# Six Toeplitz groups ahead of the second normalisation's transposes, in six PSUM banks

**Profile.** The page is one execution under the profiler, slowest core; times in us unless marked ns, Lnnn a source line. Parts: engine busy times, 40 slices in busy tenths (PEclk is TensorE's granted clock), DMA queues, the critical chain, the costliest instruction groups (busy, mean ns, idle before and its releaser), DMA issues.

```text
span 677.5 us, 13874 instructions; the slowest of 8 cores (670.1 to 677.5 us)
## 1 busy us (share of the span) xinstructions
PE 618.7 (91%) x4848; PEld 590.9 (87%) x4848; DVE 461.2 (68%) x1010; ACT 451.3 (67%) x977; POOL 409.0 (60%) x469
## 2 busy tenths in 40 slices
PE   2728898999889999999899999999899999899898
PEld 2328798899879999999889999899889999899887
DVE  8831466678855577678775577678775577688775
ACT  8406776588747666678766766588866666388453
POOL 1220599556366599656375699466375699466354
PEclk9959999999989999999999999999999999999999
DMA  7946700100077510100087600100086200000023
GB/s 200 237 104 120 174 1 1 49 26 2 8 215 215 181 49 1 50 26 1 1 250 215 201 1 1 50 25 2 11 260 216 94 1 1 1 1 2 1 109 138
DMA packets 40252, 54.93 MB, mean 81 GB/s; under 512 B 17766, under 2 KB 29760, under 8 KB 39728
## 3 DMA queue, kind: packets, MB, share of 16 engines
q1 hardware_dynamic: 40064, 51.16, 26.4%
q10 hardware_dynamic: 120, 2.89, 1.8%
HBM read 37.11 MB, written 16.93 MB: 80 GB/s over the span
## 4 chain that ended last, share of the span: by engine, by line
PE 72%; DVE 8%; POOL 6%; DMA 6%; SPq 3%; issue 3%; ACT 1%; DVEq 0%; POOLq 0%; ACTq 0%
PE ps L955 13%; PE ps L872 6%; PE ps L874 6%; PE ps L873 6%; PE ps L787 6%; POOL x L515 5%; PE ps L829 4%; PE ps L834 4%; PE ps L850 4%; PE ps L830 4%; PE ps L831 4%; PE ps L930 4%; PE ps L889 3%; PE ps L893 3%; PE ps L815 3%
## 5 line engine op out<-in xcount | busy, mean ns | idle before, releaser
L515 POOL TENSOR_TENSOR x<-x,turn 100x322 f32<-100x322 f32 x128 | 159.2, 1265 | 19.7 <-DVE turn L1256 15.6
L494 POOL TENSOR_TENSOR gates<-G,gates 64x256 fp32r<-64x256 f32 x168 | 119.8, 713 | 80.4 <-ACT gates L607 73.4
L541 POOL TENSOR_TENSOR parts<-turn,parts 128x400 fp32r<-128x400 f32 (+1 forms) x84 | 85.6, 1021 | 67.6 <-ACT parts L696 66.6
L1256 DVE TENSOR_TENSOR turn<-ps,turn 100x322 f32<-100x322 f32 x128 | 63.1, 494 | 62.4 <-ACT turn L616 62.1
L616 ACT ACTIVATE turn<-ps 100x322 f32<-100x322 f32 x128 | 56.3, 441 | 66.7 <-PE ps L834 66.1
L872 PE MATMUL ps<-gates,parts 128*100 128x256 f32 x324 | 95.4, 294 | 1.6 <-DVE x L1314 1.2
L873 PE MATMUL ps<-gates,parts 128*100 128x256 f32 x324 | 90.8, 280 | 0.0
L874 PE MATMUL ps<-gates,parts 128*100 128x256 f32 x324 | 90.8, 280 | 0.0
L787 PE MATMUL ps<-toep,xring 128*100 128x128 f32 x542 | 69.3, 279 | 19.9 <-DMA toep<-kdram 16.6
L829 PE MATMUL ps<-Wh,parts 128*100 128x322 f32 x256 | 83.6, 327 | 1.3 <-DVE turn L1256 0.9
L1341 DVE TENSOR_TENSOR turn<-ps,w1c 128x400 f32<-128x400 f32 (+1 forms) x84 | 46.9, 559 | 53.0 <-PE ps L930 52.0
(11 more groups left out here) (156 smaller groups left out, 1590.2 us busy)
## 6 DMA issues: line engine op xcount, KB each, us to landing
out_dram<-turn SPq DMA_DIRECT2D x80, 200.0 KB, 2.6
xring<-in_xc_dram SPq DMA_DIRECT2D x30, 400.0 KB, 4.8
x<-in_xt_dram SPq DMA_DIRECT2D x60, 192.0 KB
x<-in_xt_dram ACTq DMA_DIRECT2D x1, 2712.0 KB
toep<-kdram SPq DMA_DIRECT2D x8, 224.0 KB, 6.9
xring<-in_xc_dram SPq DMA_DIRECT2D x7, 200.0 KB, 4.7
G<-in_xc_dram SPq DMA_DIRECT2D x1, 1400.0 KB, 28.0
turn<-in_xc_dram SPq DMA_DIRECT2D x1, 1250.0 KB, 30.6
```

The costliest lines, as they stand in the source:

```text
L494: pool.tensor_tensor(gates[r, GL + at:GL + at + n, r], G[r, GP * g:GP * g + n, :], gates[r, GH + at:GH + at + n, r].bitcast(F32), ALU.subt ...
L515: pool.tensor_tensor(dst, dst, glu[s % 2][0:TK].rearrange("p c f -> p f c"), ALU.add).then_inc(residual_added, 1)
```

**Old kernel.**

| | us |
|---|---|
| median of 3 runs (lowest, highest) | 680.62 (679.55, 682.4) |
| the profiled execution's own time | 679.27 |
| span of its slowest core | 677.5 |
| PE busy (share of the span) | 618.7 (91%) |
| DVE, ACT, POOL busy | 461.2, 451.3, 409.0 |
| PE idle before `s4d`, for the gating product on DVE (line 1314), in total | 3.4 in 3 waits |
| PE idle before the last phase's transposes (line 930), for the normalised values | 2.5 in 4 waits |
| PE idle before the convolution (line 955), for line 1226 on DVE | 6.0 in 9 waits |

**Computes.**

```python
y = s4d(u)                    # along the 64 channels: causal convolution with K (a Toeplitz matrix
                              # for each frequency), + D*u, exact gelu, Wout (161 -> 322), GLU
x = y + x                     # residual
g = sigmoid(conv1x1(layernorm(x, w0, b0), Wg, bg))
x = conv1x1(x, Wi, bi)
out = conv3x1(layernorm(x * g, w1, b1), Wc, bc)      # both norms per token over (C, F)
```

**Change tried.** Groups 6 to 11 are issued ahead of the transposes, in banks 0, 1, 6, 7, 4 and 5. Groups in banks 0 and 1 no longer wait for the gating; those in 6 and 7 wait for gating group 19 as before, those in 4 and 5 for the last one. Groups 12 and 13, in place of 10 and 11, follow the first two transposes, and the later steps interleave 14 to 20. The gelus move with their groups, and the first two convolutions, which use banks 4 and 5, wait for the gelus of groups 10 and 11. Two loads of `xring` (groups 18 to 20) move from steps 10 and 11 of the SP queue to step 2. The load of group 13's slice stays at step 1, behind the first token load, which waits for the first transposes.

```diff
-LN2_BANKS = {LN2_PAIR[0] + i: bank for i, bank in enumerate((0, 1, 6, 7))}
-EARLY = 12
+LN2_BANKS = {LN2_PAIR[0] + i: bank for i, bank in enumerate((0, 1, 6, 7, 4, 5))}
+EARLY = 14
 EARLY_LAST = 2
 LEAD = 2
...
                     for u, (slot, n) in enumerate(XUNITS):
                         before = XSLOTS + slot + n - 1
-                        if more and step == (before - LEAD if before >= EARLY else 1):
+                        if more and step == (before - LEAD if before >= EARLY else 1 + before // 12):
                             load_x(j + 1, 2, u)
...
-                for g in range(LN1_UNITS[1], early - EARLY_LAST - 2):
+                for g in range(LN1_UNITS[1], early - EARLY_LAST - 3):
                     gelu(j + 1, g)
                 act.wait_ge(norm_step_done, LN * j + LN)
                 norm(1)
-                for g in range(max(LN1_UNITS[1], early - EARLY_LAST - 2), early - EARLY_LAST):
+                for g in range(max(LN1_UNITS[1], early - EARLY_LAST - 3), early - EARLY_LAST - 1):
                     gelu(j + 1, g)
                 for g in range(NG):
-                    if early and early - 1 <= g + LEAD - 1 < NG:
+                    if early and early <= g + LEAD - 1 < NG:
                         gelu(j + 1, g + LEAD - 1)
                     high(g)
...
                     if early and g == 0:
-                        for k in range(early - EARLY_LAST, early - 1):
+                        gelu(j + 1, early - EARLY_LAST - 1)
+                    if early and g == 1:
+                        for k in range(early - EARLY_LAST, early):
                             gelu(j + 1, k)
...
-                if j and g in LN2_BANKS:
+                if j and LN2_BANKS.get(g, 0) >= 6:
                     pe.wait_ge(gated_ready, NG * (j - 1) + NG - 1)
+                if j and LN2_BANKS.get(g, 0) in (4, 5):
+                    pe.wait_ge(gated_ready, NG * j)
...
                     if k >= 2:
                         pe.wait_ge(out_evacuated, NG * j + k - 1 + PRESET)
+                    elif early:
+                        pe.wait_ge(gelu_done, NG * (j + 1) + early - EARLY_LAST - 1 + k)
```

**Predicted.** PE was taken to set the pace at each boundary but for two short holes. Terms -5.6 + 10.2 + 4.5 - 5.7 + 0.5 = +3.9 us gave 684.5 us, range 677 to 690 us.

**Outcome.** Slower: a run takes 1.7% more time than it did.

The changed kernel takes 691.61 us (median of 6 runs) beside 679.9 us for the kernel before in the same runs. The ratio is 1.0172, 95% interval [1.0155, 1.0189]: slower by about 11.7 us. One of the six runs, at 712.5 us, had the cores of one die at a lower clock (0.914 to 0.937), and without it the median is 691.24 us.

A forecast was written before the change was run, and what follows sets the result against it.

The forecast's parts named there:

- the wait: At each of three boundaries, PE would stand 3.4 us for group 13's late `xring` load, 10.2 us in all.
- the half clock: After PE's hole at each boundary, about 3 us of work at clock 0.50 would cost 1.5 us, 4.5 in all.
- the delay gives part back: Later convolutions would mostly lose their waits on stores and the slow clock after the first: 4.2 + 1.5 = 5.7 us.
- the steps that lose their product: Two steps losing the product that covered DVE, plus 450 KB of loads moved ahead of the stores, would cost 0.5 us.
- both holes of PE: Holes of 1.12 us before four Toeplitz groups and 0.74 us before first transposes would fill, gaining 5.6 us in all.

**Why the direction was right and the size wrong.**

**The cause.** The change made the kernel slower because PE now waits for data. Group 13's Toeplitz product was moved right behind the first transposes, while the load of its inputs stayed in the SP queue behind a token load that waits for those same transposes. PE stood 2.4 to 4.3 us in each of three boundaries (10.7 us in all on the slowest core), and in 20 of the 24 cases on the eight cores it then ran about 3 us or longer at half clock. With that one load issued earlier the changed kernel took 677.56 us, 14.1 us less, and was 2.5 us faster than the kernel before.

**Right: the wait.** The prediction worked out a wait of 3.4 us a boundary, 10.2 us in all, from the place of the load in the queue and a landing time of 3.8 us in the trace before. The slowest core's waits were 3.61, 3.97 and 3.11 us. On that core, at the second boundary, the load took 4.3 us to land; on the quickest core three waits of 2.6 to 2.8 us were seen.

**Right: the half clock, a little dearer.** The prediction allowed 1.5 us a boundary for it, 4.5 us in all. On the quickest core, after a wait of 2.64 us the clock was 0.50, the lower of its two levels (1.2 and 2.4 GHz), and that last phase took 1.5 us longer than one with a wait of 2.70 us after which it stayed at full speed. The Trainium skill, "TensorE: Matmul & The Clock Gate", section "HAM oscillation — how this bites in real kernels", describes a wait for the next slice of data that sends the array back to the throttled clock; this trace agrees, with 0.50 for about 3 us behind the wait. In the mean of the cores a fall of about 3 us cost 1.6 us and one of about 7 us 2.9 us; the slowest core had two short ones and a long one, some 6 us. Filling most of the wait with idle products took the time from 691.61 to 689.15 us.

**Wrong: "the delay gives part back", 5.7 us.** The prediction took the waits of the convolutions, 2.49 us in the first boundary and 0.84 in the second, for waits on output stores that a later start would hide, and the clock's fall after the first with them. Nothing like it was given back: in the stretch that holds the three boundaries (150 to 560 us of the span) the convolution waited 3.9 to 5.3 us for DVE on the eight cores before, and 4.6 to 5.5 us after. The lines behind the two waits, on core 5 of the kernel before, differ:

```profile
197.02 0.57 DVE L1226 TENSOR_TENSOR turn<-ps,obias 128x400 f32<-128x400 f32 x1 [2.37 <-DMA out_dram<-turn]
...
350.84 1.33 DVE L1329 TENSOR_SCALAR x<-x,rstd,nmr 100x512 f32<-100x512 f32 x1
...
352.08 0.56 DVE L1226 TENSOR_TENSOR turn<-ps,obias 128x400 f32<-128x400 f32 x1
```

The 2.49 us wait is behind a store (2.37 us of idle time on DVE), and it was on this core only: here the first boundary cycle, from first transposes to first transposes, took 153.3 us, where the others' took 150.3. Such a wait comes and goes: with group 13's load early, one of 1.75 us behind a store came at the same convolution, again on one core only, so it could not be counted on at every first boundary. The 0.84 us wait is no store's at all, and one as long is there after the change. On core 6 of the changed kernel, first boundary, in the timeline:

```profile
193.44 0.54 DVE L1335 TENSOR_SCALAR x<-x,rstd,nmr 100x512 f32<-100x512 f32 x1
...
196.80 1.35 DVE L1335 TENSOR_SCALAR x<-x,rstd,nmr 100x512 f32<-100x512 f32 x1
196.81 2.23 POOL L541 TENSOR_TENSOR parts<-turn,parts 128x400 fp32r<-128x400 f32 x2
...
198.07 0.56 DVE L1232 TENSOR_TENSOR turn<-ps,obias 128x400 f32<-128x400 f32 x1
...
198.78 0.42 PE L961 MATMUL ps<-parts,Wself_h 128*128 128x400 f32 x1 [1.03 <-DVE turn L1232]
```

A normalisation step on DVE took 1.35 us, where the same step took 0.54 us three microseconds before, while POOL worked beside it from the same moment; the move out of PSUM stands behind it, and the convolution behind that. The kernel before has the same picture: 1.33 us for the step above, and 1.31 us with 1.00 us of wait on core 1. The Trainium skill, "SBUF — State Buffer", section "SBUF: two separate sides", says that VectorE and GpSimd share a pair of ports under an exclusive lock, and that of two operations that need the pair the later one blocks; 1.35 beside 0.54 us would fit such a block, but no run here tried it, so why the step is slow stays open. In both kernels the wait comes at the eighth convolution of the phase: it belongs to that step, and the later start moved it along and hid nothing.

**Wrong in size: the steps that lose their product, 0.5 us.** The prediction took the change to fill both holes of PE ahead of the last phase, 5.6 us, and set 0.5 us in all against it, for later loads and for two steps that lose the product that covered DVE. The holes did close, but for 0.30 us before the transposes: from the end of one last phase to the first transposes of the next, core 1 took 108.39 us before and 108.40 us after, with two groups more in that stretch. But with the two groups gone a last phase without a wait or a fall of the clock is only 1.1 us shorter (41.9 us before, 40.8 after), where the two groups take 1.86 us by themselves. In the changed kernel with group 13's load early the whole gain is 2.5 us, where these two terms promised 5.1; from first transposes to first transposes it takes 149.8 us in the mean of the cores and boundaries beside 150.6. Its first last phase on core 0, beside that of the kernel before on core 1, shows where the rest went. The tenth convolution, which now has no product of `s4d` ahead of it, waits for DVE:

```profile
202.54 0.42 PE L959 MATMUL ps<-parts,Wself_h 128*128 128x400 f32 x1 [0.31 <-DVE turn L1230]
```

It begins 2.19 us after the ninth, beside 2.52 us in the kernel before, a saving of 0.33 us; the ninth begins 1.45 us after the eighth, beside 2.30 us, a saving of 0.85 us for the same loss of a group. So about 0.5 us stays on DVE at the tenth. Another 0.2 us goes at the third and fourth: two gelus (1.13 us, on core 5) now run on ACT ahead of the third high part, the step to the third convolution takes 1.75 us beside 1.46, and the one to the fourth gives 0.1 us of it back. In the second boundary seven of the eight cores lose up to 1 us more at the end of the phase (on core 0, ahead of the last convolution), which was not followed further.

**The sum.** With the terms as measured, core 1 has three waits (10.7 us) and two short falls of the clock and a long one (some 6 us), less the 3.2 us by which three last phases are shorter: 13.5 us, where its three last phases grew by 14.0 us. The forecast of 3.9 us fell short by the 5.7 us that nothing gave back, by about 2 us of gain that the steps without their product kept, and by 2 us for clock and waits. The misses all lie on one side.

**What to carry to other kernels.**

When a product is moved forward, follow each of its inputs back to the queue that loads it, and see what the queue waits for ahead of that load; a load behind a wait on the very engine that wants it cannot leave before that engine is nearly there. A wait of PE can cost twice, once as idle time and, in 20 of 24 cases here, once more as slow clock, so price both. And before counting an existing wait as absorbed by a delay, look one step further back in the timeline: a wait that belongs to another engine's step can move along with the delay, as it did here. A product that is taken out of a step may have been covering another engine, so look at what the step waits for without it.

**What the runs showed of the hardware.**

A PE wait of 2.70 us left the clock at 1.00, and one of 2.64 us on the same core was followed by about 3 us at 0.50, so waits of this length fall on either side. In the changed kernel with group 13's load early, a wait of 1.75 us behind a store, on core 3 alone, was followed by 0.50 for about 3 us too. The same 200 KB load took 3.0 to 3.2 us to land on core 6 and 3.5 to 4.3 us on core 1, in the same execution. The cores already differ before the first boundary: their first transposes began between 180.7 and 186.3 us after the change and between 179.9 and 185.1 us before it.
